# A fused attention and quantized MLP kernel: the rows of the fourth weight piece go to another buffer, with new order tables

### What is the reference?

```python
def fp4_quant_dequant(x):                      # blocks of 16 along the last dim
    xb = x.reshape(shape[:-1] + (shape[-1] // BLOCK, BLOCK))
    scale = jnp.maximum(jnp.max(jnp.abs(xb), axis=-1, keepdims=True) / 6.0, 1e-12)
    xn = xb / scale
    q = _GRID[jnp.searchsorted(_MID, jnp.abs(xn))] * jnp.sign(xn) * scale
...
x = x + tanh(g_xattn[0]) * xattn(ctx, layernorm(x), mask, b)     # 8 heads, 77 keys
h = silu(fp4_linear(ln2, w_gate)) * fp4_linear(ln2, w_up)        # ln2 = layernorm(x)
x = x + tanh(g_ffn[0]) * fp4_linear(h, w_down)
```

### What was edited?

Piece 3 (the up weights of group 0) no longer has its rows loaded into w_rows but into the two halves of h, with a semaphore of its own. The load waits until the value half has been copied out of h and the bias has been made; the first two silus wait until the maxima of piece 3 have been taken. Pieces 2, 4, 5 and so on share w_rows as before, so that piece 4's rows now wait for the maxima of piece 2. All five order tables are new. Counted over the table of TensorE, the W matmuls behind the first QT step rise from 15 to 43, and those ahead of it fall from 23 to 17. The set of steps ahead of GU0 on TensorE is the same, apart from the W counts. The pieces, the cells and the arithmetic are unchanged.

```diff
--- before.py
+++ after.py
@@ -54,7 +54,10 @@
 
 SCALE_STEPS = 3
 
-W_BUFS, ROW_BUFS, W_SLOTS, WD_SLOTS, HT_SLOTS = 3, 1, 3, 4, 6
+
+AHEAD = 3
+
+W_BUFS, W_SLOTS, WD_SLOTS, HT_SLOTS = 3, 3, 4, 6
 
 
 PIECES = [(1, "up"), (1, "gate"), (0, "gate"), (0, "up"), (0, "down"), (1, "down"), (2, "up"), (2, "gate"),
@@ -213,60 +216,60 @@
 
 
 SYNC_STEPS = """
-XD0 KD0 XD1 XD2 V0 XD3 WD0 WD1 XD4 WA2 XD5 XD6 WD2 WB2 WA3 WE2 WD3 WB3 XD7 WE3 WA4 WD4 WA5 WB4 WE4 WA6 WD5 WB5 WD6
-WE5 WA7 WB6 WA8 WE6 WA9 WB7 WE7 WD7 WA10 WD8 WB8 WB9 WE8 WA11 WE9 WD9 WB10 WD10 WA12 WB11 WE10 WA13 WE11 WB12 WA14
-WD11 WB13 WE12 WD12 WB14 WD13 WA15 WE13 WA16 WD14 WE14 WB15 WA17 WB16 WE15 WD15 WB17 WE16 WD16 WD17 WE17 OS0 OS1 OS2
+XD0 KD0 XD1 V0 XD2 XD3 WD0 WD1 XD4 WA2 XD5 WA3 WD2 WB2 XD6 WE2 WA4 WB3 WD3 WE3 WD4 XD7 WA5 WB4 WE4 WB5 WD5 WE5 WA6
+WA7 WB6 WA8 WE6 WD6 WD7 WB7 WA9 WB8 WE7 WA10 WD8 WB9 WA11 WE8 WB10 WD9 WE9 WA12 WD10 WE10 WB11 WA13 WD11 WB12 WE11
+WA14 WE12 WD12 WB13 WA15 WD13 WE13 WB14 WD14 WE14 WA16 WB15 WA17 WD15 WE15 WB16 WD16 WE16 WD17 WB17 WE17 OS0 OS1 OS2
 OS3 OS4 OS5 OS6 OS7
 """
 
 VECTOR_STEPS = """
-LN0 LA0 B0 KC0 KC1 LN1 LA1 LN2 SM0 LA2 LN3 SM1 LA3 WS0 SM2 WI0 SM3 WS1 YR0 LN4 YM0 WI1 YA0 YR1 WQ0 YM1 SM4 YA1 SM5
-LA4 Z0 WS2 ZA0 YR2 WI2 YM2 LN5 YR3 SM6 YA2 YR4 YM3 LA5 WL0 WQ1 YA3 SM7 XS0 YM4 XI0 SM8 YA4 YR5 WS3 Z1 WI3 ZA1 WL1 XQ0
-YM5 LN6 YA5 LA6 YR6 WQ2 WL2 XS1 SM9 SM10 YM6 XI1 YA6 WL3 YR7 Z2 SM11 XQ1 YR8 YM7 YM8 YR9 YA7 ZA2 YA8 XL0 YR10 YM9 WS4
-YA9 WQ3 XS2 YM10 YA10 XL1 XI2 WI4 SM12 Z3 YR11 ZA3 YM11 YA11 Z4 WS5 XQ2 SM13 LN7 LA7 ZA4 Z5 HM0 ZA5 XS3 XI3 HM1 WI5
...
+LN0 LA0 B0 KC0 KC1 LN1 LA1 SM0 LN2 LA2 SM1 LN3 SM2 LA3 SM3 WS0 YR0 WI0 YR1 YM0 YM1 YA0 WS1 SM4 WI1 WQ0 YA1 SM5 LN4
+YR2 Z0 YM2 WS2 YR3 LA4 ZA0 WI2 YA2 LN5 YM3 SM6 WQ1 WL0 YR4 YA3 SM7 Z1 LA5 XS0 ZA1 WS3 XI0 WI3 YM4 SM8 YA4 LN6 WL1 YR5
+LA6 YR6 XQ0 YM5 YM6 YA5 WQ2 XS1 SM9 SM10 WL2 XI1 YA6 YR7 WL3 YM7 Z2 XQ1 SM11 YR8 YA7 YM8 YR9 ZA2 YM9 XL0 YA8 WS4 YA9
+WQ3 YR10 WI4 YM10 XS2 YA10 XL1 XI2 SM12 YR11 LN7 YM11 YA11 Z3 Z4 ZA3 WS5 XQ2 ZA4 HM0 SM13 XS3 LA7 WI5 XI3 HM1 HS0
...
 DO23
 """
 
 GPSIMD_STEPS = """
-LP0 LP1 LP2 LP3 WU0 WG0 WU1 XP0 LP4 LP5 WG1 XU0 WU2 XP1 XG0 LP6 WG2 XU1 WU3 XG1 XP2 WF2 WG3 XU2 WF3 XP3 XG2 XP4 LP7
...
+LP0 LP1 LP2 LP3 WU0 WG0 WU1 LP4 XP0 WG1 LP5 XP1 XU0 WU2 LP6 XG0 WG2 XU1 WU3 XG1 XP2 WF2 WG3 XU2 WF3 XP3 XG2 XP4 LP7
...
 HU24 HG24 HU25 HG25 HU26 HG26
 """
 
 SCALAR_STEPS = """
-Q0 TH0 QC0 VC0 Q1 EX0 QC1 EX1 PC0 Q2 PC1 EX2 Q3 QC2 WR0 PC2 EX3 QC3 EX4 PC3 EX5 PC4 WH0 WR1 PC5 XN0 Q4 EX6 QC4 EX7
-PC6 Q5 WH1 PC7 XR0 EX8 QC5 WR2 PC8 WH2 XN1 WH3 Q6 EX9 EX10 PC9 XR1 PC10 XH0 EX11 WC2 PC11 WR3 XN2 QC6 XH1 WC3 XR2
-EX12 SI0 PC12 SI1 XN3 EX13 XH2 XN4 Q7 XR3 PC13 SI2 WR4 HR0 QC7 XH3 XR4 SI3 XN5 EX14 EX15 HH0 SI4 SI5 WR5 PC14 PC15
...
+Q0 TH0 QC0 VC0 Q1 EX0 QC1 EX1 PC0 Q2 PC1 EX2 EX3 QC2 PC2 Q3 WR0 PC3 EX4 QC3 EX5 PC4 PC5 WH0 WR1 Q4 XN0 QC4 EX6 EX7
+PC6 Q5 PC7 WH1 XN1 EX8 XR0 QC5 WR2 PC8 WH2 Q6 EX9 WH3 EX10 PC9 XR1 PC10 XH0 EX11 WC2 PC11 WR3 QC6 XH1 XN2 WC3 EX12
+SI0 XR2 SI1 PC12 XN3 EX13 XH2 XN4 PC13 XR3 Q7 SI2 QC7 SI3 XH3 HR0 WR4 EX14 XR4 HH0 XN5 PC14 EX15 SI4 PC15 HR1 SI5 XH4
...
 HR25 HH24 HH25 HR26 HH26
 """
 
 TENSOR_STEPS = """
-W18 KT0 W5 QT0 GT0 W2 SC0 SC1 QT1 PT0 SC2 SC3 PT1 PV0 QT2 PV1 QT3 PT2 SC4 SC5 PV2 PT3 SC6 PT4 WT0 PV3 PT5 PV4 W1 PV5
-SC7 QT4 PT6 SC8 PT7 WT1 SC9 PV6 QT5 PV7 W1 PT8 WT2 W1 WT3 PV8 SC10 W8 PT9 SC11 PT10 XT0 PV9 PV10 PT11 W2 XT1 QT6 PV11
-GU0 SC12 GU1 PT12 SC13 GU2 XT2 PV12 PT13 GU3 QT7 PV13 XT3 GU4 SC14 HT0 SC15 GU5 PT14 GU6 PT15 XT4 PV14 PV15 GU7 HT1
-XT5 GU8 DN0 GU9 DN1 HT2 GU10 DN2 XT6 DN3 HT3 GU11 DN4 DN5 XT7 GU12 DN6 HT4 DN7 GU13 GU14 GU15 HT5 GU16 DN8 HT6 DN9
...
+W14 KT0 GT0 W3 QT0 W2 SC0 W7 SC1 QT1 W2 PT0 SC2 SC3 PT1 PV0 PV1 QT2 PT2 W1 SC4 PT3 QT3 SC5 PV2 PV3 PT4 SC6 PT5 WT0
+PV4 PV5 SC7 QT4 W13 SC8 PT6 PT7 PV6 W1 WT1 QT5 W5 SC9 W5 PT8 W3 WT2 W2 SC10 WT3 W1 PV7 PV8 PT9 SC11 PT10 XT0 PV9 PV10
+PT11 W1 XT1 QT6 PV11 GU0 SC12 GU1 SC13 PT12 GU2 XT2 PV12 PT13 GU3 QT7 PV13 XT3 SC14 GU4 SC15 HT0 PT14 GU5 PT15 XT4
+PV14 PV15 GU6 HT1 GU7 XT5 GU8 HT2 GU9 DN0 DN1 GU10 DN2 XT6 HT3 DN3 GU11 DN4 DN5 GU12 XT7 HT4 DN6 DN7 GU13 GU14 GU15
...
 """
 
 
@@ -325,7 +328,7 @@
         x_code = codes[:, code_size(1024) + code_size(512):]
 
 
-        w_rows = sb("w_rows", [P, ROW_BUFS, 1024])
+        w_rows = sb("w_rows", [P, 1, 1024])
         w_scales = sb("w_scales", [P, 2, top_size(64) + 64 + TOP_ROW])
         w_spread = sb("w_spread", [P, 2, 2 * D_MODEL])
         spread = nc.dram_tensor("spread", (len(PIECES), 2 * 16 * 1024), F32, kind="Internal").ap()
@@ -389,7 +392,7 @@
         x_round, x_quant = sem("x_round"), sem("x_quant")
         xT_hi_made, xT_lo_made = sem("xT_hi_made"), sem("xT_lo_made")
         w_loaded = [sem(f"w_loaded{n}") for n in range(W_BUFS)]
-        rows_loaded = [sem(f"rows_loaded{n}") for n in range(ROW_BUFS)]
+        rows_loaded, ahead_loaded = sem("rows_loaded"), sem("ahead_loaded")
         scales_stored = [sem(f"scales_stored{n}") for n in range(2)]
         scales_spread = [sem(f"scales_spread{n}") for n in range(2)]
         w_tops, w_scale, w_units, w_codes = sem("w_tops"), sem("w_scale"), sem("w_units"), sem("w_codes")
@@ -448,6 +451,10 @@
                 return tanh_made, 1
             return {"QT": qT_made, "PT": pT_made, "XT": xT_lo_made, "HT": hT_lo_made, "WT": wT_lo_made}[name], n + 1
 
+        def rows_before(i):
+
+            return [j for j in range(TURNED, i) if j != AHEAD]
+
         def w_piece(i):
 
             n = piece_size(i)
@@ -456,7 +463,8 @@
         def w_row_scales(i):
 
             n = piece_size(i)
-            return w_rows[:, spread_before(i) % ROW_BUFS, 0:n], w_scales[:, i % 2, 0:top_size(64)], w_scales[:, i % 2, top_size(64):]
+            rows = h[:].rearrange("p b n -> p (b n)") if i == AHEAD else w_rows[:, 0, :]
+            return rows[:, 0:n], w_scales[:, i % 2, 0:top_size(64)], w_scales[:, i % 2, top_size(64):]
 
         def w_factors(i, which):
 
@@ -528,7 +536,7 @@
             def load_rows(i):
                 buf = w_row_scales(i)[0]
                 sync.dma_start(buf, w_by_rows[:, PIECE_START[i]:PIECE_START[i + 1]]
-                               ).then_inc(rows_loaded[spread_before(i) % ROW_BUFS], 16)
+                               ).then_inc(ahead_loaded if i == AHEAD else rows_loaded, 16)
 
             def load_weights(i):
                 sync.dma_start(w_piece(i)[0], w_by_chunks[:, PIECE_START[i]:PIECE_START[i + 1]]
@@ -550,8 +558,11 @@
                 if stage == "V":
                     sync.dma_start(v_in, ctx_kv[:, D:2 * D]).then_inc(v_loaded, 16)
                 if stage == "WA":
-                    if n >= TURNED + ROW_BUFS:
-                        sync.wait_ge(w_tops, n - ROW_BUFS + 1)
+                    if n == AHEAD:
+                        sync.wait_ge(v_scaled, 1)
+                        sync.wait_ge(bias_made, 5)
+                    elif rows_before(n):
+                        sync.wait_ge(w_tops, rows_before(n)[-1] + 1)
                     load_rows(n)
                 if stage == "WD":
                     if n - W_BUFS >= TURNED:
@@ -772,6 +783,8 @@
                     if b >= 2:
 
                         act.wait_ge(turn_filled, TURN["HT", unit_of(b - 2, 1)] + 1)
+                    else:
+                        act.wait_ge(w_tops, AHEAD + 1)
                     act.wait_ge(gu_ps, n + 1)
                     act.activation(h_tile(b, i), gu[n % 3][:, 0, 0:w],
                                    ACT.Silu).then_inc(silu_made, 1)
@@ -908,8 +921,10 @@
                     if n < TURNED:
                         buf = w_piece(n)[0]
                         dve.wait_ge(w_loaded[n % W_BUFS], 16 * (n // W_BUFS + 1))
+                    elif n == AHEAD:
+                        dve.wait_ge(ahead_loaded, 16)
                     else:
-                        dve.wait_ge(rows_loaded[spread_before(n) % ROW_BUFS], 16 * (spread_before(n) // ROW_BUFS + 1))
+                        dve.wait_ge(rows_loaded, 16 * (len(rows_before(n)) + 1))
                     if n >= TURNED + 2:
                         dve.wait_ge(scales_stored[n % 2], 32 * ((n - TURNED) // 2))
                     elif n >= 2:
```

More of the change, by code:

```diff
@@ L222 @@
 VECTOR_STEPS = """
-LN0 LA0 B0 KC0 KC1 LN1 LA1 LN2 SM0 LA2 LN3 SM1 LA3 WS0 SM2 WI0 SM3 WS1 YR0 LN4 YM0 WI1 YA0 YR1 WQ0 YM1 SM4 YA1 SM5
-LA4 Z0 WS2 ZA0 YR2 WI2 YM2 LN5 YR3 SM6 YA2 YR4 YM3 LA5 WL0 WQ1 YA3 SM7 XS0 YM4 XI0 SM8 YA4 YR5 WS3 Z1 WI3 ZA1 WL1 XQ0
-YM5 LN6 YA5 LA6 YR6 WQ2 WL2 XS1 SM9 SM10 YM6 XI1 YA6 WL3 YR7 Z2 SM11 XQ1 YR8 YM7 YM8 YR9 YA7 ZA2 YA8 XL0 YR10 YM9 WS4
-YA9 WQ3 XS2 YM10 YA10 XL1 XI2 WI4 SM12 Z3 YR11 ZA3 YM11 YA11 Z4 WS5 XQ2 SM13 LN7 LA7 ZA4 Z5 HM0 ZA5 XS3 XI3 HM1 WI5
-HS0 YR12 XL2 XQ3 XS4 HI0 XI4 YR13 YM12 YM13 YA12 HM2 HQ0 YA13 Z6 WQ4 XL3 ZA6 SM14 SM15 XS5 WS6 HM3 XQ4 HS1 XI5 HI1
@@ new lines @@
+YR2 Z0 YM2 WS2 YR3 LA4 ZA0 WI2 YA2 LN5 YM3 SM6 WQ1 WL0 YR4 YA3 SM7 Z1 LA5 XS0 ZA1 WS3 XI0 WI3 YM4 SM8 YA4 LN6 WL1 YR5
+LA6 YR6 XQ0 YM5 YM6 YA5 WQ2 XS1 SM9 SM10 WL2 XI1 YA6 YR7 WL3 YM7 Z2 XQ1 SM11 YR8 YA7 YM8 YR9 ZA2 YM9 XL0 YA8 WS4 YA9
```

(28 more changed lines are left out.)

8 lines of the change are left out of this document (4 added, 4 removed).

### Where does the old version spend its time?

How to read it: one execution, slowest core, us unless ns; L and a number is a source line. 1 busy time by engine, 2 the same in 40 slices (tenths; PEclk the granted TensorE clock), 3 DMA queues, 4 the chain that set the end, 5 groups by cost and what they waited for, 6 DMA issues and landing times.

```text
span 256.3 us, 4305 instructions; the slowest of 8 cores (251.8 to 256.3 us)
## 1 busy us (share of the span) xinstructions
PE 247.8 (97%) x1324; PEld 210.5 (82%) x1324; DVE 176.0 (69%) x479; ACT 130.7 (51%) x270; POOL 190.0 (74%) x185
## 2 busy tenths in 40 slices
...
DMA packets 14295, 27.50 MB, mean 107 GB/s; under 512 B 5670, under 2 KB 5926, under 8 KB 14272
## 3 DMA queue, kind: packets, MB, share of 16 engines
...
## 4 chain that ended last, share of the span: by engine, by line
PE 82%; DMA 6%; DVE 4%; POOL 4%; issue 1%; ACT 1%; SPq 1%; DVEq 0%; POOLq 0%
PE gu L1068 16%; PE gu L1070 16%; PE gu L1069 16%; PE tr L978 7%; PE down L1092 7%; PE down L1094 7%; PE down L1093 7%; DMA h<-ctx_kv 3%; PE att L1041 2%; DMA w_spread<-spread 2%; DMA spread<-w_scales 2%; POOL w_in L603 1%; PE att L1028 1%; POOL w_in L648 1%; PE gu L1028 1%
## 5 line engine op out<-in xcount | busy, mean ns | idle before, releaser
L1068 PE MATMUL gu<-wgu_hi,xT_hi 128*128 128x512 f32 (+1 forms) x192 | 74.3, 387 | 0.0
L1070 PE MATMUL gu<-wgu_hi,xT_lo 128*128 128x512 f32 (+1 forms) x192 | 72.1, 376 | 0.0
L1069 PE MATMUL gu<-wgu_lo,xT_hi 128*128 128x512 f32 (+1 forms) x192 | 72.0, 375 | 0.0
L432 DVE TENSOR_SCALAR codes<-codes 128x544 uint16<-128x544 uint16 (+3 forms) x53 | 25.4, 480 | 27.0 <-ACT codes L677 26.9
L776 ACT ACTIVATE h<-gu 128x256 f32<-128x256 f32 (+1 forms) x48 | 17.2, 364 | 51.0 <-PE gu L1070 40.0
L1070 PEld LDWEIGHTS gu<-wgu_hi,xT_lo 128*128 128x128 f32 x192 | 36.6, 190 | 6.7
L1068 PEld LDWEIGHTS gu<-wgu_hi,xT_hi 128*128 128x128 f32 x192 | 36.8, 191 | 6.0
L1069 PEld LDWEIGHTS gu<-wgu_lo,xT_hi 128*128 128x128 f32 x192 | 36.6, 191 | 5.9
L603 POOL TENSOR_TENSOR h<-codes,scales 128x512 f32<-128x512 f16 (+2 forms) x27 | 23.9, 887 | 20.8 <-DVE codes L432 19.4
L603 POOL TENSOR_TENSOR h<-h,scales 128x512 f32<-128x512 f32 (+2 forms) x27 | 24.3, 901 | 17.5 <-DVE scales L807 17.4
L656 POOL TENSOR_TENSOR w_in<-codes,w_spread 128x1024 f32<-128x1024 f16 (+1 forms) x16 | 35.2, 2201 | 2.6 <-DVE codes L432 2.4
...
## 6 DMA issues: line engine op xcount, KB each, us to landing
...
```

What stands on the lines that cost most here:

```text
L432: engine.tensor_scalar(run_of(bits, m, CODE_ROW), gapped_code(bits, m), ROUNDER, ROUNDER, ALU.add, ALU.subtract).then_inc(done, 1)
L1068: pe.matmul(dst, xT_hi[:, t, k, :], hi, start=(k == 0), stop=False)
L1069: pe.matmul(dst, xT_hi[:, t, k, :], lo, start=False, stop=False)
L1070: last = pe.matmul(dst, xT_lo[:, t, k, :], hi, start=False, stop=(k == KD - 1))
```

### How long did it take before?

| what | before |
|---|---|
| time, median of 3 runs (lowest to highest) | 256.69 us (256.26 to 258.59) |
| profiled execution: its time, span of its slowest core (7) | 258.07 us, 256.3 us |
| spans of cores 0 to 7 | 252.1, 255.2, 252.7, 252.5, 252.0, 252.0, 251.8, 256.3 us |
| mean granted TensorE clock, core 1, core 7, the other six | 0.993, 0.985, 1.000 |
| granted clock on core 7 from 35 to 45, 45 to 50, 50 to 55 us | 0.93, 0.50, 0.96 |
| granted clock on core 1 from 0 to 20 us, and later | 0.91, 1.00 |
| busy on core 7: TensorE, VectorE, ScalarE, GpSimd | 97%, 69%, 51%, 74% |
| TensorE busy on core 4 in 0 to 20, 20 to 35, 35 to 45, 45 to 150 us | 17.60, 14.35, 9.74, 105.0 us |

### What happened to the run time?

The edit cost 0.79% of the run time.

| | before | after |
|---|---|---|
| time, median (lowest to highest) | 256.69 us of 3 runs (256.26 to 258.59) | 258.69 us of 20 runs (257.94 to 259.22 in the 18 that the ratio uses) |
| ratio after to before, 95% interval | | 1.0079 (1.0053 to 1.0106) |
| profiled execution: time, span of its slowest core | 258.07, 256.3 us (core 7) | 259.19, 257.4 us (core 3) |
| earliest core of it: span, first gate and up matmul | 251.8 to 252.0 us, 44.00 us | 254.9 us, 46.82 us |
| first gate and up matmul, all eight cores | 44.00 to 46.86 us | 46.82 to 49.29 us |

The kernel became 0.8% slower, which is 2.0 us. A typical core lost more, 3.1 us; the slowest core, which sets the time, lost less, since it had stood further from the others before.

A forecast was written before the change was run, and what follows sets the result against it. The prediction took TensorE to bound the kernel. From 256.7 us it added 1.5 us for the front (-1.2 -0.3 +3.0) and took off 2.5 us for the clock on the slowest core: 255.7 us, range 252.8 to 259.3.

The forecast's parts named there:

- TensorE bounds the kernel: Whole kernel: TensorE busy without a gap from the first gate and up matmul at 44.0 us; only front and clock can change.
- 28 more fillers: Front, TensorE: 28 more W matmuls cost 3.6 us if nothing else leaves TensorE idle; about 1.5 us idle to fill.
- the +3.0 us term: Front of an undisturbed core: W matmuls and waits together add 3.0 us.
- six fewer fillers at the start: Start of TensorE: six fewer W matmuls give nothing back, as the first loads set that time.
- the 1.12 us wait of a transpose: Front: TensorE's wait for piece four's quantized x should go, as spread scales land about 1.2 us earlier; -1.2 us.
- the value load: Front: issued one DMA earlier, worth at most 0.5 us; counted as -0.3 us.
- with fewer waits the clock falls less: Slowest core: the clock should fall less often or for a shorter time; -2.5 us.
- The other side: Whole kernel: W matmuls cost their full 3.6 us, a core still drops clock, 259.5 us; slower by over 1% had 0.19.

### Why was the prediction wrong?

The main cause of the measured 0.8%: the new order tables let VectorE stand idle for 2.9 us more ahead of the first gate and up matmul (in the first 40 us it is busy for 34.56 us on core 4 before and for 31.62 on core 6 after), and VectorE, nearly full behind that, cannot make it up. On twelve cores of eleven kernels, with VectorE idle for 5.4 to 10.9 us of the first 40, the first gate and up matmul came 38.3 to 38.7 us after zero plus that idle time, whichever engine it had waited for. This measures the loss but does not by itself name the engine, as the same sum is nearly as even on ScalarE (37.6 to 38.3 us). What points at VectorE is that in the kernel after it is busy for 24.57 of the 25 us from 15 to 40, and ScalarE for 23.36. No run took work off one of the two alone, so that part is read from the trace and not tested. Behind that matmul nothing was lost (208.0 us to the end before, 208.1 after).

That the tables make the loss is shown from both sides: with the buffer change alone, on the old tables, that matmul came at 44.19 us, and with all five tables put back in the front, and the buffer change kept, at 44.43 us, where the median of all cores' spans went from 255.8 us to 252.9 us (252.7 before).

How the loss is made up, on a core with a full clock:

- 1.4 us are TensorE's first steps. It gets 14 and 3 fillers where it had 18 and 5, the small gate product stands ahead of the first transposes, and 7 fillers between the first two logits. The first logits took 1.23 us instead of 0.69 and the second came at 11.45 instead of 9.68 us. VectorE waited 2.67 and 0.98 us for logits instead of 0.88 and 0.28. With these steps alone put back the first gate and up matmul came 1.4 us earlier (45.41 instead of 46.82 us), and the ratio to the kernel before was 0.9997 (0.9948 to 1.0046). That the array starts at a slow rate and is released from it by activity is what the Trainium skill says (TensorE: Matmul & The Clock Gate, section "What's actually happening"); by the durations this trace agrees, with the two steps of 1.23 and 0.69 us. With the old first steps, the first logits were at the fast rate on 7 of 8 cores before and on 6 of 8 in this run, with the new ones on none of 8 after. Whether the fewer fillers or the wait for the gate's load (below) keeps the rate low, and what part of the 1.4 us is the rate and what the 7 fillers, no run separates; by the starts on core 6, 0.39 us of the second logits' delay was there when the first began, 0.61 is the rate and 0.78 the fillers.
- The other 1.2 to 1.4 us are in the new orders of the engines taken together. Putting back three of VectorE's steps besides moved its wait to two later ones (0.41 and 0.76 us); putting back all its steps to there moved it to ScalarE's first weight codes (1.38 us); putting back the first 20 us of every engine moved it behind 20 us (0.82, 0.43 and 1.16 us). Only the whole front brought VectorE's idle time back to 5.8 us of the first 40 (5.4 before, 8.4 after). So no single step of it can be named.

Point by point:

- That TensorE bounds the kernel, so that the change can act only on the front and on the clock: right in where the change acts. That the front was counted in TensorE's time was the failed step. The forecast named waits of the reordered VectorE and ScalarE, but only as what the fillers would stand in, and put no size on them. TensorE's busy time there is partly fillers, which can go without the front getting shorter, while VectorE did 34.56 us of work in 40; what the new tables cost is the 2.9 us that VectorE idles more.
- That 28 more fillers cost up to 3.6 us (3.0 us in the sum, with the waits of the reordered engines): wrong in kind. With all 43 fillers behind the first transposes taken out, the first gate and up matmul came 0.7 us earlier at most (46.15 instead of 46.82 us) and the ratio was still 1.0049 (1.0010 to 1.0088). They mark waits more than they make them; in that run VectorE was busy for 24.74 of the 25 us from 15 to 40, against 24.57 with the fillers. The size of the +3.0 us term was near the loss by chance.
- That six fewer fillers at the start give nothing back: true and too little. With TensorE's first steps put back (the six fillers, the gate product's place, and no 7 fillers between the logits) 1.4 us came back.
- That the 1.12 us wait of a transpose goes, as the scales of piece 3 come earlier: right in kind, on the cores that had it. The maxima of piece 3 start 16.4 us ahead of the first gate and up matmul (core 6 after, 30.38 us) instead of 15.2 (core 4 before, 28.84 us), so they are 1.3 us earlier against the rest, though 1.5 us later counted from the start, since the whole front is late. GpSimd had waited 1.64 us for these scales on core 7 before and waits for them on no core after; there the transpose stands 3.16 to 3.18 us behind the transposes ahead of it on every core, as on six cores before (3.64 on core 1 and 4.24 on core 7). The new order does this, not the buffer: with the buffer change alone on the old tables, the transpose still waited 0.47, 0.66 and 1.13 us on three cores. But the 1.2 us were taken off the sum of a core that runs at the full clock throughout, and those six had no such wait.
- That the value load, issued one DMA earlier, gives 0.3 us: nothing of it is seen. It is issued at 2.04 instead of 2.50 us, and the copy of the value half starts at 8.84 us (core 6 after) as it did at 8.80 (core 4 before), with no wait for that load in either. The three terms, -1.2 -0.3 +3.0, made the front +1.5 us, where a full-clock core measured +2.8 and the median core +3.1, in the whole span.
- That with fewer waits the clock falls less, worth 2.5 us on the slowest core: right in part. The drop to half the clock at the first gate and up matmul is gone (0.50 on core 7 from 45 to 50 us before, 1.00 on all cores after). Against core 4, it had cost core 7 2.9 us: 1.5 between the late transpose and the first gate and up matmul, 1.4 behind that matmul. But on three cores the mean granted clock of the first 20 us is 0.91 (one core before), and the share of cores under 0.995 rose from 19 to 45%. The slowest core stands 1.1 us above the median core in the runs after and 2.6 us in those before: 1.5 us came back (0.9 to 1.7 with the kernel before as it ran beside the four sets of experiments, 2.5 with every run counted).
- The sum was +1.5 - 2.5 = -1.0 us. With the measured terms it is +3.1 - 1.5 = +1.6 us, and the ratio of the runs side by side gives +2.0. The other side was named, 259.5 us by the fillers at their full 3.6 us and a core at the lower clock; the 258.69 us came close to it, by another way.

The slowest core of the profiled execution after, core 3, shows one more cost of the new start. The small product of the gates stands ahead of the first transposes, and its four-byte load was late there:

```profile
7.59 0.58 PE L1025 MATMUL tr<-columns,wd_hi 1*128 1x2 f32 x2 [2.39 <-DMA columns<-g_ffn]
```

Its first transposes of the queries began at 8.72 us, against 7.22 on core 6, its second logits at 13.66 against 11.45, and its first gate and up matmul at 49.29 against 46.82. TensorE waits for this load on seven of the eight cores, for 0.29 to 2.39 us. In the kernel before, that product stands behind the transposes and waits on no core.

The buffer change itself, which gives this change its name, did no harm: alone on the old tables the kernel measured 0.9938 (0.9887 to 0.9989) of the time before. The new tables need it: with the rows of piece 3 loaded into the old buffer again, VectorE waited 1.0 to 2.1 us for them on five cores, and the ratio was 1.0139 (1.0060 to 1.0219, from 4 runs) instead of 1.0079 (1.0053 to 1.0106); the intervals overlap, so that the traces show this and the times alone do not. That the change measured below 1 on the old tables rests on the slowest core, since the median core was the same; the cause of that stays open.
